# Degree factors and own rows made four blocks at a time, four instead of six turned row blocks, edge indices computed first, edge steps and the corrections product placed later

**Profiler page.** One profiled execution on the slowest core, in us unless ns is written; L12 is line 12 of the kernel. 1 busy time (PEld: TensorE's weight loads), 2 busy tenths in 40 slices (PEclk: granted clock), 3 DMA queues, 4 the chain that ended last, 5 costly groups with the idle time before them and its releaser, 6 DMA issues.

```text
span 255.0 us, 3787 instructions; the slowest of 8 cores (248.5 to 255.0 us)
## 1 busy us (share of the span) xinstructions
PE 219.8 (86%) x1386; PEld 132.2 (52%) x1386; DVE 142.2 (56%) x376; ACT 110.6 (43%) x210; POOL 158.1 (62%) x135
## 2 busy tenths in 40 slices
PE   5699999999999979999949980299979998399990
PEld 3244444444455544444438870188947885238470
DVE  0322132323455889999764110877977457989252
ACT  1656376515996503000055430025595596057000
POOL 5488888878807888889888718308479519435100
PEclk9589999999999999999999996589999999679996
DMA  5999999999999973799942998002000100000011
GB/s 136 199 320 300 325 281 294 316 311 324 315 306 301 336 251 78 239 308 366 373 130 42 291 325 252 0 3 82 3 0 1 45 0 3 0 0 0 9 45 44
DMA packets 19516, 44.32 MB, mean 174 GB/s; under 512 B 4325, under 2 KB 4962, under 8 KB 19490
## 3 DMA queue, kind: packets, MB, share of 16 engines
q1 hardware_dynamic: 16690, 43.08, 53.5%
q0 software_dynamic: 2800, 0.92, 3.6%
HBM read 39.18 MB, written 4.72 MB: 172 GB/s over the span
## 4 chain that ended last, share of the span: by engine, by line
POOL 54%; issue 26%; PE 10%; DVE 6%; DMA 2%; ACT 1%; SPq 0%; DVEq 0%; POOLq 0%; ACTq 0%
POOL arena L367 43%; PE ps L614 9%; POOL arena L373 5%; POOL arena L377 4%; DMA arena<-x 2%; POOL arena L383 1%; DVE arena L994 1%; DVE arena L1119 1%; ACT L713 1%; DVE arena L993 0%; DVE arena L990 0%; POOL arena L390 0%; DVE arena L992 0%; PE ps L530 0%; PE ps L624 0%
## 5 line engine op out<-in xcount | busy, mean ns | idle before, releaser
L367 POOL DMA_INDIRECT arena<-adj,arena x80 | 111.0, 1387 | 39.9 <-issue 35.8
L440 PE MATMUL ps<-arena 128*128 128x512 f16 x512 | 115.5, 386 | 3.8 <-DVE arena L855 3.8
L440 PEld LDWEIGHTS ps<-arena 128*128 128x128 fp8e4 x512 | 50.2, 99 | 63.6 <-ACT arena L697 4.0
L548 PE MATMUL ps<-arena 128*128 128x256 f16 x512 | 60.3, 280 | 3.5 <-ACT arena L737 3.3
L548 PEld LDWEIGHTS ps<-arena 128*128 128x128 fp8e4 x512 | 51.0, 100 | 11.8 <-issue 4.0
L704 ACT ACTIVATE arena<-arena 128x1024 fp8e4<-128x1024 f32 x30 | 31.6, 1055 | 27.1 <-DMA arena<-adjT 25.7
L377 POOL TENSOR_TENSOR arena<-arena 128x512 f16<-128x512 f32 x16 | 21.0, 1313 | 26.0 <-ACT arena L754 26.0
L855 DVE SCALAR_TENSOR_TENSOR arena<-arena 128x512 f16<-128x512 f32 x16 | 11.1, 696 | 37.1 <-ACT arena L713 34.8
L1043 DVE SCALAR_TENSOR_TENSOR arena<-arena 128x1024 fp8e4<-128x1024 f32 x20 | 23.7, 1218 | 0.0
L614 PE MATMUL ps<-arena 128*128 128x256 f16 (+1 forms) x144 | 22.5, 316 | 0.0
L709 ACT ACTIVATE arena<-ps 128x512 f32<-128x512 f32 x8 | 4.8, 597 | 37.7 <-PE ps L440 25.0
(11 more groups left out here) (202 smaller groups left out, 185.5 us busy)
## 6 DMA issues: line engine op xcount, KB each, us to landing
arena<-adjT SPq DMA_DIRECT2D x30, 512.0 KB
arena<-adj SPq DMA_DIRECT2D x20, 512.0 KB
arena<-x SPq DMA_DIRECT2D x16, 256.0 KB
acc_tab<-arena SPq DMA_DIRECT2D x16, 256.0 KB
arena<-x SPq DMA_DIRECT2D x4, 1024.0 KB, 14.3
arena<-adj,arena POOLq DMA_INDIRECT x80
arena<-adjT SPq DMA_DIRECT2D x4, 256.0 KB, 6.1
arena<-wkT SPq DMA_DIRECT2D x1, 1024.0 KB
```

Of the source, the lines that this page charges most:

```text
L367: pool.indirect_dma_start(valid[:, c:c + 1], None, adj_flat, bass.IndirectOffsetOnAxis(ap=idx[:, c:c + 1], axis=0)).then_inc(s_valid, 16)
L440: r = nc.tensor.matmul(ps[:, n % 4 if n >= 8 else n, :], adjT8[:, j, n * P:(n + 1) * P], xhl[:, j, part], start=(j == part == 0), stop=(j ...
L548: r = nc.tensor.matmul(ps[:, k % 4, 0:OWN], sym8[:, j, k * P:(k + 1) * P], own[:, j, part], start=(j == part == 0), stop=(j == NB - 1 and ...
```

**Old kernel.**

| | before |
|---|---|
| time, median of 3 | 256.93 us |
| profiled execution | 257.1 us; span of its slowest core, core 2: 255.0 us |
| spans of the eight cores | 248.5 to 255.0 us |
| mean granted TensorE clock, by core | 0.937 to 0.968 |
| busy: TensorE matmul, VectorE, ScalarE, GpSimd | 219.8, 142.2, 110.6, 158.1 us |
| chain that ended last | GpSimd 54%, of it the lookups (L367) 43% of the span; issue 26%; TensorE 10% |
| granted clock 10 to 20, 160 to 180, 220 to 235 us | 0.78, 0.80, 0.80 (1.00 between 20 and 128 us) |

**Task.**

```python
# x (2048, 512), adj (2048, 2048) of 0/1 with a full diagonal, pairs (10000, 2), values below 1500
# layer 0: attention over the pairs that are edges of adj
sub, obj = pairs[:, 0], pairs[:, 1]
q = (x[sub] @ Wq.T + bq).reshape(-1, 8, 64)
k = (x[obj] @ Wk.T + bk).reshape(-1, 8, 64)
att = ((q * k).sum(-1) / 8.0).T
scores = zeros((8, n, n)).at[:, sub, obj].set(att)
scores = where(adj == 0, -inf, scores)
scores = scores.at[:, di, di].set(1e-07)
x = layernorm(x + (softmax(scores, axis=2).sum(axis=0) / 8) @ x)
# layer 1
a = (adj + adj.T) * 0.5 + I
dinv = a.sum(axis=1) ** -0.5
y = (adj @ (dinv[:, None] * a * dinv[None, :])) @ x
out = layernorm(x + y)
```

**Patch.**

`TURNED` goes from 6 to 4, so 24 half rows of adj are loaded instead of 20, into slots at other addresses. Degrees, their roots and own rows are made by fours of row blocks, between the loaded half rows. VectorE computes the edge indices ahead of the first low part of x; ScalarE's first activation is a copy of one element of the warm-up operand. The first pass of the first product leaves two blocks instead of four for a second round. The second load of x is issued in three quarters ahead of the stores of the first product's blocks 8 to 11. The edge steps on VectorE and TensorE stand about one column block later, and the corrections product stands inside the last product, with the edges' row work behind the last row steps.

```diff
-TURNED = 6
+TURNED = 4
...
-        rows_in = [place(at * K, [P, N // 2], f32) for at in (128, 132, 136, 140, 176, 180, 160, 164)]
+        rows_in = [place(at * K, [P, N // 2], f32) for at in (176, 180, 160, 164, 168, 172, 136, 140)]
...
-            for b in range(12):
+            def load_again(q):
+                sp.wait_ge(s_ownhi, 4 * q + 4)
+                sp.wait_ge(s_ownlo, q + 1)
+                sp.dma_start(x_again[:, 4 * q:4 * q + 4], x.rearrange("(b p) d -> p b d", p=P)[:, 4 * q:4 * q + 4]).then_inc(s_again[q], 16)
+
+            for b in range(8):
                 store_acc(b)
             sp.wait_ge(s_mm1, NB)
             sp.wait_ge(s_adjii, NB)
-            sp.wait_ge(s_ownhi, NB)
-            sp.wait_ge(s_ownlo, NB // 4)
-            for q in range(4):
-                sp.dma_start(x_again[:, 4 * q:4 * q + 4], x.rearrange("(b p) d -> p b d", p=P)[:, 4 * q:4 * q + 4]).then_inc(s_again[q], 16)
+            for q in range(3):
+                load_again(q)
+            for b in range(8, 12):
+                store_acc(b)
+            load_again(3)
             for b in range(12, NB):
                 store_acc(b)
...
+            LAST = NB // 8
+            for j in range(NB - LAST):
...
-                dense(n, NB - QUARTER, NB)
+                dense(n, NB - LAST, NB)
             for j in range(NB - QUARTER):
                 pe.wait_ge(s_cast, cast_count(1, j))
                 for n in range(GB, GB + 4):
                     dense(n, j, j + 1)
-                turn(*SYM_ORDER[j])
+                if j < 2 * TURNED:
+                    turn(j)
...
             for k, q in order:
                 times_m(k, q * QUARTER, (q + 1) * QUARTER)
-                if (k, q) == (5, 1):
+                if (k, q) == (5, 2):
                     prefix()
                 elif (k, q) == (6, 2):
                     fill()
-                elif (k, q) == (7, 2):
+                elif (k, q) == (7, 1):
                     pair_rows()
...
-                elif (k, q) == (12, 2):
+                elif (k, q) == (12, 1):
                     score_rows()
                     slot_degrees()
-                elif (k, q) == (13, 3):
+                elif (k, q) == (14, 0):
                     row_sums()
                 elif (k, q) == (14, 3):
                     select_y(0, 13)
-                elif (k, q) == (15, 2):
-                    corrections()
-            select_y(13, NB - 1)
-
...
                 product(m, range(NB // 2), cols, bank)
-            select_y(NB - 1, NB)
+                if m == 0:
+                    corrections()
+            select_y(13, NB)
...
+            act.wait_ge(s_warm, 1)
+            A.activation(early_root, warm[:, 0:1], ACT.Copy)
...
+            def own_rows(g):
+                four = slice(4 * g, 4 * g + 4)
+                act.wait_ge(s_deg, g + 1)
+                A.activation(root[:, four], root[:, four], ACT.Sqrt).then_inc(s_root, 1)
+                act.wait_ge(s_dinv, g + 1)
+                for b in range(4 * g, 4 * g + 4):
+                    A.activation(own[:, b, 0], adjT8[:, b, 0:OWN], ACT.Copy, scale=dhi32[:, b:b + 1]).then_inc(s_ownhi, 1)
+
+            act.wait_ge(s_cast, cast_count(1, NB - 1))
+            own_rows(0)
+            for n in range(8, 12):
+                keep(n)
+            own_rows(1)
+            keep(12)
+            keep(13)
+            own_rows(2)
+            keep(14)
+            keep(15)
+            own_rows(3)
...
             V.memset(warm, 0.0).then_inc(s_warm, 1)
             V.memset(csum, 0.0).then_inc(s_csum0, 1)
-            low_x(0)
 
             dve.wait_ge(s_raw, 32)
...
-            for b in range(1, NB):
+            for b in range(NB):
                 low_x(b)
...
+            def degrees(g):
+
+                four = slice(4 * g, 4 * g + 4)
+                for half in range(2):
+                    for b in range(4 * g, 4 * g + 4):
+                        dve.wait_ge(*half_of(b, half))
+                link(V.tensor_tensor(symsum[:, four], ssum[:, four, 0], ssum[:, four, 1], ALU.add))
+                V.tensor_scalar(root[:, four], symsum[:, four], 0.5, 1.0, ALU.mult, ALU.add).then_inc(s_deg, 1)
...
+                dve.wait_ge(s_root, g + 1)
+                link(V.reciprocal(dinv[:, four], root[:, four]))
+                link(V.tensor_scalar(dhi[:, four], dinv[:, four], OS, None, ALU.mult))
+                V.tensor_copy(dhi32[:, four], dhi[:, four]).then_inc(s_dinv, 1)
+                link(V.scalar_tensor_tensor(dlo[:, four], dinv[:, four], OS, dhi[:, four], ALU.mult, ALU.subtract))
+                V.tensor_tensor(own[:, four, 1], adjT8[:, four, 0:OWN], deep(dlo[:, four], OWN),
+                                ALU.mult).then_inc(s_ownlo, 1)
...
+            degrees(0)
+            loaded(0, 1, 2, 3, 4, 5, 6, 7)
+            degrees(1)
+            for b in range(4, 8):
                 add_diagonal(b)
-            own_low(12)
+            loaded(8, 9, 10, 11, 12, 13, 14, 15)
+            degrees(2)
+            for b in range(8, 12):
+                add_diagonal(b)
+            loaded(16, 17, 18, 19, 20, 21, 22, 23)
+            degrees(3)
+            for b in range(12, NB):
+                add_diagonal(b)
...
             for k in range(4, NB):
+                if k == 7:
+                    slot_indices()
                 low_y(k - 1)
-                if k == 4:
+                if k == 5:
                     pick_valid()
-                elif k == 5:
+                elif k == 6:
                     slot_hots()
...
-                elif k == 14:
+                elif k == 15:
                     slot_factors()
                 for b in range(rows_by(k - 1), rows_by(k)):
                     rows_step(b)
             low_y(NB - 1)
-            slot_rows()
             for b in range(rows_by(NB - 1), NB + 2):
                 rows_step(b)
+            slot_rows()
             row_changes()
```

More of the change, by code:

```diff
@@ L111, in gnn_resnorm_kernel @@
         junk_diag = place(m_.at, [P, NB, P], f16)
-        warm = place(m_.at, [P, 2 * P], f16)
+        warm = place(m_.at + 4608, [P, 2 * P], f16)
         acc_slot = place(144 * K, [P, D], f32)
@@ L233, in gnn_resnorm_kernel @@
         LOADED = list(range(TURNED, NB))
-        SYM_ORDER = [(b, h) for b in range(TURNED) for h in range(2)] + [(b, h) for b in LOADED for h in range(2)]
+        SYM_ORDER = [("turned", t) for t in range(2 * TURNED)] + \
+                    [("loaded", n) for n in range(2 * len(LOADED))]
+        ROW_SLOT = [n % 8 if n < 16 else (n - 16) % 6 for n in range(2 * len(LOADED))]
         KEPT_BY_DVE = 8
         SUM_BANK, SLOT_BANK, PREFIX_BANK, CORR_BANK, SELECT_BANK, OUT_BANKS = 5, 5, 4, 7, 6, (0, 1, 2)
-        ROWS_BY = (0, 1, 2, 3, 4, 5, 7, 8, 9, 11, 13, 14, 15, 16)
+        ROWS_BY = (0, 1, 2, 3, 5, 7, 8, 9, 11, 12, 14, 14, 15, 16)
         def rows_by(k):
@@ L252, in cast_count, with added, half_of, row_loaded @@
             return g * NB + j + 1 + (min(j + 1, SPLIT) if g == 0 else SPLIT)
-        def added(b, half):
-            return s_sym, SYM_ORDER.index((b, half)) + 1
+        def added(kind, n):
+            return s_sym, SYM_ORDER.index((kind, n)) + 1
+        def half_of(b, half):
+            return added("turned", 2 * b + half) if b < TURNED else added("loaded", 2 * (b - TURNED) + half)
+        def row_loaded(n):
+            return s_rows_in[ROW_SLOT[n]], 16 * ROW_SLOT[0:n + 1].count(ROW_SLOT[n])
         def kept(n):
@@ L281, in load_adj @@
                 b, half = LOADED[n // 2], n % 2
+                slot_n = ROW_SLOT[n]
                 if n >= 8:
[L283 to L286, removed]
+                    sp.wait_ge(*added("loaded", max(m for m in range(n) if ROW_SLOT[m] == slot_n)))
+                elif 2 <= n < 6:
+                    sp.wait_ge(s_cast, cast_count(1, NB - 8 + n - 2))
+                elif n < 2:
                     sp.wait_ge(s_xlo, NB)
-                sp.dma_start(rows_in[n % 8], adj_rows[b, :, half * HALF:(half + 1) * HALF]).then_inc(s_rows_in[n % 8], 16)
+                sp.dma_start(rows_in[slot_n], adj_rows[b, :, half * HALF:(half + 1) * HALF]).then_inc(s_rows_in[slot_n], 16)
             sp.dma_start(raw, pairs.rearrange("(p c) f -> p c f", p=EP)).then_inc(s_raw, 16)
@@ L377, in low_v @@
                 G.tensor_tensor(vhl[:, b, 1], x_again[:, b], vhl[:, b, 0], ALU.subtract).then_inc(s_vlo, 1)
-            for b in range(4):
+            for b in range(5):
                 attended(b)
@@ L384, in _ @@
                                         bass.IndirectOffsetOnAxis(ap=at, axis=0)).then_inc(s_edgex, 16)
-            for b in range(4, 10):
+            for b in range(5, 8):
                 attended(b)
-                low_v(b - 4)
+            low_v(0)
+            low_v(1)
             pool.wait_ge(s_proj, 2)
@@ L391, in _ @@
                                     bass.IndirectOffsetOnAxis(ap=subI, axis=0)).then_inc(s_accslot, 16)
[L392 to L395, removed]
```

(120 more changed lines are left out.)

8 lines of the change are left out of this document (2 added, 6 removed).

**Predicted.** Until about 164 us GpSimd's lookups were taken to bound the kernel, then what follows them. Minus 2.5 us up to the flags and minus 5.5 behind were given as about minus 8.5: 248.4 us, range 243.5 to 253.5.

**After the run.** Slower: a run takes 5.4% more time than it did.

The kernel became slower. It took 270.5 to 271.8 us, the kernel before 256.8 to 258.5 us; the ratio is 1.0535 (95% interval 1.0477 to 1.0593). Executions in which one or two cores alone were longer, as happens with either kernel (up to 326.39 us, before up to 323.28 us), are left out of all times here, also the profiled one of 293.13 us, in which core 5 moved next to nothing from 100 to 120 us (DMA share 0.10).

A forecast was written before the change was run, and what follows sets the result against it.

The forecast's parts named there:

- The first part: Up to TensorE's flags, about 164 us before: only what moves GpSimd's lookups counts; sum minus 2.5 us.
- Earlier start of the lookups: GpSimd's lookups wait 4.14 us for VectorE's indices; with indices first they start near 6.2: minus 3.5 us.
- Lookups slowed by four more of VectorE's additions of loaded half rows: A lookup beside such an addition takes 2.19 us instead of 1.21; four more additions cost about 2 us.
- Landing of the last lookup: It took 3.6 us while x was being loaded again; with that load earlier, minus 1 us.
- Behind the flags: On TensorE after the flags from the lookups: gains said to come together to minus 5.5 us.
- one more quarter of a column block ahead of the wait at the corrections product: One more quarter of the second product on TensorE stands ahead of the wait: minus 0.9 us.
- that wait itself: Corrections product no longer holds TensorE in mid second product, having 5 us of the last product ahead: minus 4.6 us.
- the clock: TensorE's clock of 0.80 in the stretch behind the corrections stall may recover, for another 1 us.
- the edges' row work: Now standing last, it may give back 1 us ahead of the changed rows.
- The way to a slower kernel: Lookups slowed by 6 us or more, TensorE's clock low, edge steps ending behind the last product: 260 us; slower 0.05.

The follow-up runs named there:

- only the first part of the change: Kernel with everything ahead of the second product as changed and all behind the own rows as in the kernel before; 251.9 and 253.5 us, ratio 0.9844.

**Why the prediction was wrong.**

The forecast was 248.4 us, 8.5 us less than before; measured were 270.5 to 271.8 us against 256.8 to 258.5 us.

**The main cause.** The change also put GpSimd's work behind the lookups in another order and asked for more row steps per column block, and the forecast put both at nothing, without a reason. The order alone is worth some 11 us: with it put back the kernel took 259.7 to 262.9 us. In the new order GpSimd waits for the keys' and queries' projections after eight additions instead of ten. It stood still for 13.6 us there, and then its backlog was ready, as the low parts now lag by six blocks: it ran end to end. VectorE's product of keys and queries, whose two operands lie in SBUF, was held for that whole run: 9.34 us instead of 1.07 us, and TensorE waited 10.7 us for the scores. Put into the kernel before, together with the product's new form, the order costs 10 us (265.3 to 268.7 us, product 11.55 us). The form does nothing: in its old form the product took 9.34 us as well, at 270.2 us in all.

Part of the 10.7 us is not the product. With the denser row steps, VectorE's step for the ninth row block stands ahead of its bias additions on keys and queries, and in the new order GpSimd's addition for that block stands behind its wait for the projections. So VectorE waited 9.68 us for GpSimd and began these additions 3.9 us after TensorE had finished the projections (198.24 against 194.31 us). With GpSimd's order put back, or with the new order in the kernel before with its sparser row steps, VectorE waited at that place for TensorE alone.

The Trainium skill, page "SBUF — State Buffer", section "Who interferes with whom", states that a VectorE instruction with two SBUF inputs contends with a GpSimd instruction that reads SBUF, and that issue order, not the shape of the operation, decides who blocks. The trace agrees that the product is held, and that its form does not matter (9.34 us in both). As to the order it differs: in the changed kernel seven GpSimd operations began after the product's record did, and it was held for all seven. In the kernel with order and row steps put back it got in between two of them (1.08 us), and so it did in the kernel before (1.07 us), where GpSimd ran end to end as well. So a run without a pause is not by itself enough to hold it; what decides at such a boundary is open, and nothing here isolates it.

**The second cause.** The number of row blocks that VectorE and ScalarE begin to normalise: one or two more by each of the column blocks 7 to 13, worth some 8 us. This work stands ahead of ScalarE's high part of the gathered x, which the projections need, and that comes 8.9 us behind the start of the transposes it is made from, instead of 4.35 us with order and row steps put back. With GpSimd's order put back, the wait ahead of the projections was 6.0 us; with the number of row steps put back too it was 1.3 us, and the kernel took 250.5 to 253.7 us instead of 259.7 to 262.9 us.

**The first part, forecast at minus 2.5 us up to the flags of the valid pairs.** Right in direction, too small in size. TensorE had the flags at 158.44 instead of 164.09 us, 5.65 us earlier. With only the first part of the change the kernel took 251.9 to 253.5 us, 1.6% below the kernel before. The terms, on core 2:
- Earlier start of the lookups: forecast 3.5 us, measured 3.9 us (9.73 to 5.84 us).
- Lookups slowed by four more of VectorE's additions of loaded half rows: forecast plus 2 us. The 80 lookups took 143.8 us from first to last instead of 146.8 us, so 3 us less. In the stretch from 98 to 126 us the median lookup took 1.71 us instead of 2.18 us; the additions no longer stood shoulder to shoulder there, as they began earlier and were parted by degree steps. Counting the additions was the wrong measure. The forecast also read the lookups as running without a pause; they have two, of 6.15 us each, after the 39th and the 78th (6.12 and 5.78 us in the changed kernel), which stand in both kernels and so change nothing in the difference.
- Landing of the last lookup: forecast minus 1 us, measured plus 2.3 us. From the end of the last issue to VectorE's use it was 5.9 us instead of 3.6 us.
- VectorE's picking of the valid pairs took 2.9 instead of 4.0 us up to TensorE's flags product.

**Behind the flags, forecast at minus 5.5 us.** This step failed. Its terms were one more quarter of a column block ahead of the wait at the corrections product (0.9 us), that wait itself (4.6 us), the clock (1 us) and the edges' row work (1 us). They come to 7.5 us and not to 5.5 us, and with the first part's 2.5 us to 10 us and not to 8.5 us; that slip is small beside the miss. The step looked at what the change takes away from TensorE, the 4.6 us wait at the corrections and one quarter of a column block, and not at the wait that takes their place. The 4.6 us did go: in the changed kernel no wait at the corrections is left. But with GpSimd's order and row steps put back, and the edges' small steps and the corrections at their new places, the kernel took 250.5 to 253.7 us, no less than with only the first part (251.9 and 253.5 us). TensorE now asks for the row sums one quarter of a column block behind the column block whose high part ScalarE handles ahead of the exponentials. It waited 4.2 us there, where 0.2 us were waited before. In the timeline of the kernel with order and row steps put back, core 2:

```profile
201.06 1.28 ACT L801 ACT_TABLE_LOAD   x1
202.35 0.22 ACT L801 ACTIVATE arena<-arena 128x24 f32<-128x24 f32 x1
...
204.36 0.59 PE L522 MATMUL ps<-arena 64*128 64x9 f32 x2 [4.21 <-DVE arena L1009]
```

**The clock, forecast to recover.** In the changed kernel it did the opposite, behind the new waits. The 24 matmuls of the projections took 7.57 us in the changed kernel, behind 5.81 us of standing still, against 5.34 us before and 5.34 us with order and row steps put back. Windows of the changed kernel, core 2 (columns: busy us and instructions of TensorE, its weight loads, VectorE, ScalarE, GpSimd; granted clock; DMA share; GB/s), then the same stretches with order and row steps put back, where the clock did reach 1.00:

```profile
187.00:211.00 24.00, 13.28 (x76) 8.07 (x74) 14.08 (x15) 5.66 (x11) 13.87 (x12) 0.78 0.04 11
211.00:237.00 26.00, 23.78 (x163) 18.07 (x163) 14.54 (x56) 13.47 (x25) 8.22 (x7) 0.79 0.00 1
```

```profile
187.00:211.00 24.00, 19.79 (x161) 16.10 (x159) 12.82 (x42) 14.96 (x28) 16.31 (x14) 0.86 0.04 12
211.00:237.00 26.00, 26.00 (x173) 16.53 (x172) 18.93 (x56) 8.94 (x17) 6.00 (x5) 1.00 0.01 3
```

**The way to a slower kernel** was named, with 260 us, by slowed lookups and by edge steps that end too late, but the runs do not bear these causes out: the lookups were not slowed, and with the edge steps and corrections at their new places, but order and row steps put back, no time is lost or won against the first part alone.

**What stays open.** A kernel with the row steps alone put back, under GpSimd's new order, was not run, so the shares of the two, which act on each other, hold for one order of taking them out: 252.5 us with neither, 260.7 us with the row steps, 271.5 us with the order too (medians). Which part of the new order does the harm, the place of the gathers or the longer lag of the low parts, was not tried either. That the longer landing comes from more traffic is only argued: DMA was busy for a share of 1.02 instead of 0.69 of the stretch from 126 to 150 us.

**What to carry to other kernels.**

An engine off the critical path with a backlog is not harmless: ask which engine its uninterrupted run will hold, and what stands behind that instruction. Here a wait placed two additions earlier and a longer lag of the low parts behind the additions together turned a 1 us product into 9 us on the path. Ask also what now stands behind the moved wait: here one more row step on VectorE needed an addition that GpSimd ran only after that wait, and VectorE stood still for 9.68 us. When a diff reorders one engine's program, walk through that engine's new queue with the same care as through the critical engine's, the constants that set how much work falls in each step included; and for each wait that a move takes away, look for the wait that comes in its place.

**What the runs showed of the hardware.**

- A VectorE instruction of 128x512 float32 with both inputs in SBUF, which ended 0.55 us after the last GpSimd operation in its way, was held for 3, 7 and 9 GpSimd tensor operations that ran end to end (4.58, 9.34 and 11.55 us), in the forms scalar_tensor_tensor and tensor_tensor alike (9.34 and 9.34 us). It took 1.07 us where it got in at the next boundary between two of them. VectorE's moments of 128x512 float32, with one SBUF input, ran beside GpSimd in 0.69 us.
- GpSimd's lookups took up to 2.19 us beside VectorE's additions with both inputs in SBUF (in the changed kernel mostly 1.99 us, some only 1.23 us), and mostly 1.21 us beside the same additions with one input in PSUM.
- In a program of 80 lookups GpSimd paused by 5.8 to 7.1 us after the 39th and after the 78th, in the kernel before, the changed kernel, the one with only its first part and the one with order and row steps put back. Why is open.
